# Value products of two attention steps taken together, with room for twelve tiles of exponentials

## The diff under test

In layer 0, the value products of two steps are issued together behind the third score tile of every even step, and none in the odd steps. The buffer of exponentials grows in layer 0 from eight tiles to twelve: the four new ones lie in the two middle kilo-columns of `fw`, which are free at that time. ScalarE's wait for a free tile goes back by one step accordingly. Layer 1 stays as it is.

```diff
+        def probs(l, m, width):
+            m %= (12, 8)[l]
+            return Pr[:, m, 0:width] if m < 8 else fw[:, 2048 + 512 * (m - 8):2048 + 512 * (m - 8) + width]
...
-                        if n >= 2:
-                            act.wait_ge(A["av_done"], n - 1)
+                        if n >= (3, 2)[l]:
+                            act.wait_ge(A["av_done"], n - (2, 1)[l])
                         for j in range(HG):
                             act.wait_ge(A["st_ps"], m + 1)
                             w = 512 - off
-                            s.activation(Pr[:, m % 8, 0:w], bank(4 + m % 3, 0, w), ACT.Exp).then_inc(A["e_done"], 1)
+                            s.activation(probs(l, m, w), bank(4 + m % 3, 0, w), ACT.Exp).then_inc(A["e_done"], 1)
...
                         ins = mm(PS[32 * j:32 * (j + 1), 7 * 512 + off:8 * 512], Vst[:, G % 2, kt, j, :],
-                                 Pr[:, (HG * n + j) % 8, 0:512 - off], start=i == 0, stop=i == len(steps) - 1)
+                                 probs(l, HG * n + j, 512 - off), start=i == 0, stop=i == len(steps) - 1)
...
                             st_step(H, i, j)
-                            if j == 2 and before:
+                            if l == 0 and j == 2 and i % 2 == 0 and before:
+                                av_step(*two_steps[0])
+                                av_step(*two_steps[1])
+                            if l == 1 and j == 2 and before:
                                 av_step(*before)
...
+                        two_steps = (before, (H, i))
                         before = (H, i)
...
+                if l == 0:
+                    av_step(*two_steps[0])
                 av_step(*before)
```

## The computation

```python
energy = jnp.einsum('bhqd,bhkd->bhqk', q, k)
energy = energy + bias[None]             # bias_table at the clipped distance q - k
att = jax.nn.softmax(energy / (scaling * temp), axis=-1)
out = jnp.einsum('bhqk,bhkd->bhqd', att, v)
```

## The kernel as it stood

| | before |
|---|---|
| median time, us | 1244.59 (2 runs, 1244.28 to 1244.9) |
| profiled execution: time / span, us | 1239.45 / 1237.6 |
| mean granted TensorE clock | 0.935 |
| busy: PE, DVE, ACT, POOL | 1095.1 (88%), 814.6 (66%), 648.4 (52%), 202.2 (16%) us |

### Its profile

One profiled execution on the slowest core, in us unless ns is written; L12 is line 12 of the kernel. 1 busy time (PEld: TensorE's weight loads), 2 busy tenths in 40 slices (PEclk: granted clock), 3 DMA queues, 4 the chain that ended last, 5 costly groups with the idle time before them and its releaser, 6 DMA issues.

```text
span 1237.6 us, 19384 instructions
## 1 busy us (share of the span) xinstructions
PE 1095.1 (88%) x7308; PEld 509.2 (41%) x7308; DVE 814.6 (66%) x1621; ACT 648.4 (52%) x1258; POOL 202.2 (16%) x323
## 2 busy tenths in 40 slices
PE   6679999999999999999984599899999999897777
PEld 4445555552222222222232244444444467543444
DVE  6636666667877877776167588787886156555654
ACT  4412222226888888888751237566776533433434
POOL 2234554520001100101000001112221000001000
PEclk9889999998999999999986569889999999998888
DMA  4683112001011111000006202211223020000331
GB/s 128 198 218 126 48 48 92 3 1 27 24 33 37 33 38 33 11 19 12 19 3 212 68 24 76 71 43 46 104 89 122 18 78 1 1 1 0 138 137 34
DMA packets 57398, 74.63 MB, mean 60 GB/s; under 512 B 15720, under 2 KB 35032, under 8 KB 55512
## 3 DMA queue, kind: packets, MB, share of 16 engines
q1 hardware_dynamic: 48516, 62.13, 16.0%
q10 hardware_dynamic: 8788, 11.26, 3.2%
HBM read 58.18 MB, written 14.54 MB: 59 GB/s over the span
## 4 chain that ended last, share of the span: by engine, by line
PE 73%; DVE 12%; ACT 8%; issue 3%; SPq 2%; DMA 1%; ACTq 0%; POOL 0%; DVEq 0%
PE PS L1758 71%; ACT arena L1026 5%; DVE mx L1527 3%; PE PS L1771 1%; DVE arena L1326 1%; SPq L623 1%; ACT arena L1003 1%; DVE arena L1732 1%; DVE arena L1329 0%; PE PS L2194 0%; SPq L566 0%; DVE arena L1290 0%; DMA fw<-in_ffn_w 0%; DVE arena L1278 0%; SPq L573 0%
## 5 line engine op out<-in xcount | busy, mean ns | idle before, releaser
L1758 PE MATMUL PS<-arena 128*32 128x512 f32 (+13 forms) x3656 | 592.8, 475 | 59.8 <-ACT arena L1026 21.5
L1527 DVE TENSOR_REDUCE mx<-PS 128x1 f32<-128x512 f32 (+3 forms) x896 | 510.9, 624 | 179.0 <-PE PS L1758 177.6
L1026 ACT ACTIVATE arena<-PS 128x512 f32<-128x512 f32 (+3 forms) x896 | 437.3, 556 | 173.2 <-PE PS L1758 168.0
L1758 PEld LDWEIGHTS PS<-arena 128*32 128x32 f32 (+3 forms) x3656 | 157.3, 104 | 425.1 <-ACT arena L1026 152.8
L1758 PE MATMUL PS<-x_hi,w_hi_lo 128*128 128x512 f32 x320 | 165.9, 524 | 14.9 <-ACT fw L1069 10.3
L1069 ACT ACTIVATE fw<-PS 128x512 f32<-128x512 f32 x80 | 47.8, 597 | 170.9 <-PE PS L1758 170.8
L937 POOL TENSOR_TENSOR fw<-fw,arena 128x512 f32<-128x512 f32 x64 | 82.0, 1282 | 91.0 <-DVE fw L1623 90.6
L869 POOL TENSOR_TENSOR arena<-arena,fw 128x512 f32<-128x512 f32 x31 | 39.5, 1274 | 326.5 <-DMA fw<-sum_dram 326.4
L1758 PE MATMUL PS<-fw 128*128 128x512 f32 (+3 forms) x184 | 91.8, 584 | 0.0
L1758 PEld LDWEIGHTS PS<-x_hi,w_hi_lo 128*128 128x128 f32 x320 | 61.8, 193 | 58.8 <-issue 34.6
L1758 PE MATMUL PS<-arena,fw 128*128 128x512 f32 x128 | 67.3, 645 | 5.2 <-DVE arena L1714 5.2
(11 more groups left out here) (315 smaller groups left out, 1114.0 us busy)
## 6 DMA issues: line engine op xcount, KB each, us to landing
arena<-comb_dram SPq DMA_DIRECT2D x14, 1024.0 KB, 4.8
arena<-comb_dram SPq DMA_DIRECT2D x18, 512.0 KB, 7.4
fw<-sum_dram SPq DMA_DIRECT2D x31, 256.0 KB
q_dram<-arena SPq DMA_DIRECT2D x24, 256.0 KB, 3.9
k_dram<-arena SPq DMA_DIRECT2D x24, 256.0 KB, 4.1
arena<-k_dram ACTq DMA_DIRECT2D x20, 204.0 KB
arena<-q_dram ACTq DMA_DIRECT2D x20, 192.0 KB
arena<-drev_dram SPq DMA_DIRECT2D x16, 192.0 KB, 7.0
```

The source lines that it names most:

```text
L1026: s.activation(Pr[:, m % 8, 0:w], bank(4 + m % 3, 0, w), ACT.Exp).then_inc(A["e_done"], 1)
L1527: v.reduce_max(mx[:, H % 2, kh, n:n + 1], bank(ring_bank[l][U], 0, w), axis=AX.X, negate=True).then_inc(A["ring_free"], 1)
L1758: return nc.tensor.matmul(out_, lhsT, rhs, start=start, stop=stop)
```

## Timing with the edit

New time over old: 1.0454, so slower.

| | before | after |
|---|---|---|
| median time, us | 1243.14 (10 runs, 1239.64 to 1245.54) | 1299.23 (11 runs, 1288.0 to 1305.42) |
| ratio to before, 95% interval | | 1.0454 [1.0424, 1.0484] |
| profiled execution, span, us | 1237.6 | 1294.6 |
| mean granted TensorE clock | 0.935 | 0.909 |
| attention of layer 0, first to last copy of the output bank, us | 313.56 to 632.15 = 318.6 | 315.97 to 689.96 = 374.0 |

The change costs 56 us, and 374.0 - 318.6 = 55.4 us of it lie between the first and the last copy of the output bank in layer 0's attention. Line L1026 is L1031 now, L1003 is L1008, L1527 is L1532 and L1758 is L1763.

A forecast was written before the change was run, and what follows sets the result against it. Neither TensorE nor ScalarE was taken as full: they wait for each other in a loop through three score banks. 0.35 us x 64 pairs = 22 us, less about 4 us, gave 1244.6 + 18, about 1263 us, range 1238 to 1278.

The forecast's parts named there:

- the loop: Layer 0's attention: TensorE and ScalarE wait for each other, 2.43 us a step; the pair makes even steps 3.28 us.
- no return in the odd steps: Layer 0's odd steps, without value products, fall to ScalarE's 2.07 us, not lower; a pair takes 5.35 us against 5.0.
- room doesn't help: Layer 0's attention: more room for exponentials gains nothing, since the three banks of scores hold ScalarE back and stay.
- the credit of 4 us: About 4 us taken off, for eight even steps with third and fourth score products together and for output copy slack.
- 18 us forecast: Net loss predicted in layer 0's attention, added to 1244.6 us for about 1263 us.
- 0.35 us x 64 pairs: Layer 0's attention: each pair of steps takes 5.35 us against 5.0 us, 22 us in all.
- The strongest case against: TensorE limits most steps in layer 0; the saved switch, about 0.4 us a pair, gives 26 us, 1219 us; little chance.

## Review

### Why the prediction was wrong in size and right in direction

**The main cause.** Taking the value products of two steps together costs 56 us (1243.1 to 1299.2 us, ratio 1.0454 [1.0424, 1.0484]), through two effects. TensorE stays away from the score products for 0.82 us longer in every even step, and ScalarE, with only three finished score tiles, runs dry: 1.64 us a half in the four halves that ran at full clock, about 25 us in all. And TensorE's granted clock, 1.00 through nearly all of this attention before, falls to half in stretches: this is put down for the other 31 us of the 55.4 us between the first and the last copy of the output bank, and the two traces miss as much clock. With only the room for twelve tiles of exponentials and no pair the kernel took 1243.7 us, ratio 1.0007 [0.998, 1.0035].

**Right: the loop.** The prediction said that third score product, value products, a plain score product, fourth score product and one exponential form a loop of 2.43 us, and that a second step of value products adds 0.85 us to it every other step. The chain of waits shows TensorE's part at 2.57 us in place of 1.75 us, 0.82 us more. With the second value products cut to an eighth of their columns in three of four pairs it was 1.83 us, and the kernel with that and with doubled score products in odd steps took 1246.7 us against 1281.8 us with full columns.

**Right: no return in the odd steps, but the pair priced from two bases.** The prediction said that the odd step, without value products, falls to ScalarE's own 2.07 us and wins nothing more, so that a pair takes 5.35 us against 5.0 us. In the trace eight exponentials run in a row and then ScalarE idles 1.18 us. The plain pair most frequent in it, from one fourth exponential of an even step to the next, takes 5.24 us, against 4.81 to 4.85 us before: 0.4 us more, and the four halves at full clock say the same, 1.64 us for four pairs. The 5.0 us came from a count of exponentials in 50 us, the 5.35 us from the loop; two rounds of the prediction's own loop are 4.86 us, which would have made the difference 0.49 us. That 0.35 us came near 0.41 us is in part luck.

**Right: room doesn't help.** The prediction said that three banks of scores hold ScalarE back, not the tiles of exponentials. Room alone changed nothing. A fourth bank of scores, with the pair behind the fourth score product, brought the time to 1272.1 us, ratio 1.0213 [1.0131, 1.0295], but at full clock it gave back only 0.7 us a half: VectorE, whose plain scores had lost the bank, stood in the chain then. Most of that gain goes with a higher granted clock.

**Not borne out: the credit of 4 us** for steps in which the third and fourth score products are issued together, and for the slack of the output copy. In the half that starts at 528.94 us, at full clock, the pair that ends in such a step took 4.5 us where it had been 4.8 us, but the pair behind it took 7.5 us where it had been 6.0 us. The four halves at full clock, two of which contain such steps and all of which contain a copy, still come to 25 us over the attention, against the 18 us forecast.

**Wrong: the sum held TensorE's clock constant.** The step "0.35 us x 64 pairs" priced every pair at full clock. This is the term that the sum left out, without a reason, and it is the larger one: 31 us. After the change the granted clock was 0.93 from 315 to 600 us and 0.82 from 600 to 690 us, where before it was 1.00 to 600 us; where it was 0.50 on a burst of value products, from 435.6 to 439.0 us, ScalarE idled 2.70 us and not 1.18 us. That it is a cost and not a mere sign of waiting was shown in two ways. With every score product of the odd steps made twice, the clock was 1.00 up to 550 us and the kernel took 1281.8 us (ratio 1.0323 [1.0271, 1.0374]), 17 us less for 256 products more. And when these products were made three times in the last five halves, four of the first nine intervals, whose program was the same in both kernels, ran at 0.93 in place of 1.00 and took 1.62 to 1.66 us longer each. In the last halves the split stays open: the third product raised the clock there to 0.97 to 1.00 between 550 and 650 us but left the time at 1285.7 us (ratio 1.0384 [1.0311, 1.0456]). So does the exact point at which the clock falls: not every thin stretch was followed by a fall.

**What in the profile could have warned.** The prediction named the odd steps only by ScalarE's own pace, 2.07 us. It didn't go on to ask what TensorE does in that time: two bursts in one step leave the other without any, so TensorE's work becomes uneven. The Trainium skill's page "TensorE: Matmul & The Clock Gate", section "A second HAM failure mode: psum-queue depth-cycling", describes the clock swinging between its two levels in a kernel that pauses briefly between groups of products. This trace agrees: TensorE was busy for 2.96 of 3.40 us ahead of a fall to 0.50. The Trainium skill's page "Perfetto Trace Analysis", section "Matmul Optimizations", advises running products back to back in batches. Here the clock went from 1.00 to 0.93 (315 to 600 us) with the bigger batch, and came back to 1.00 up to 550 us when products were added between the batches; the measurement decides.

**The strongest case against**, TensorE as the limit and a switch saved in each pair, 1219 us, had no part in the result: each of the 15 intervals between output copies became longer.

### What to carry to other kernels

When one engine feeds another through a few PSUM banks, compare the longest stretch in which the feeder does something else with what the banks hold (here 2.57 us against three exponentials, 1.57 us). Work moved from two short stretches into one long one isn't free even though its sum stays: here ScalarE idled 1.18 us once a pair in place of 0.32 to 0.36 us twice, and a pair became 0.4 us longer. Where TensorE is near full and its clock at 1.00, ask what an uneven order does to the clock as well, and read the granted clock beside the busy time: pairs at full clock lost about 0.4 us, pairs with a stretch at 0.50 in them about 2 us. And when a try comes out at the expected time, compare halves at equal clock before believing its reason.

### What the runs showed of the hardware

TensorE's granted clock fell to 0.50 in short stretches, such as 435.6 to 439.0 us, while its records were 94% busy over 50 us (46.83 of 50.00 us at a mean clock of 0.90), the same share as before, when it stayed at 1.00. Busy time alone didn't tell the two apart: with four score banks TensorE was busy for only 45.89 of 50.00 us from 450 to 500 us, and the clock was 1.00. Added products that were thrown away raised the clock and cut the time by 17 us. The clock also varied between executions of the same instructions: the same half, with score products of odd steps made twice, took 23.36 us at 1.00 in one kernel and 24.99 us at 0.93 in another that differed only in later halves. Runs of the changed kernel scattered more: 1288.0 to 1305.4 us after, against 1239.6 to 1245.5 us before.
